# Cross-attention on one core: the second set of scores computed with the keys stationary, in place of transposing the probabilities

### What does this kernel compute?

```python
q = heads(hidden_states @ W_q)
k_t = heads(text_ehs @ W_k)
v_t = heads(text_ehs @ W_v)
scores_t = jnp.einsum('bhsd,bhtd->bhst', q, k_t) * attn_scale
probs_t = jax.nn.softmax(scores_t, axis=-1)
text_out = jnp.einsum('bhst,bhtd->bhsd', probs_t, v_t)
...
attn_scores = jnp.einsum('bhsd,bhnd->bhsn', q, k_ip) * attn_scale
qsem = jnp.einsum('bhst,bte->bhse', probs_t, text_ehs)
qsem = _l2norm(qsem)
ip_n = _l2norm(ip_ehs)
sem = jnp.einsum('bhse,bne->bhsn', qsem, ip_n)
...
fused = attn_scores + SEM_SCALE * sem
probs_ip = jax.nn.softmax(fused, axis=-1)
probs_ip = probs_ip * spatial_mask[None, None, :, None]
ip_out = jnp.einsum('bhsn,bhnd->bhsd', probs_ip, v_ip)
...
out = text_out + IP_SCALE * ip_out
out = out @ W_out + b_out
out = out + residual
```

### What does the change do?

A unit is now two heads by all 256 queries, still 10 a batch. The probabilities are no longer transposed. The scores are computed a second time with the keys stationary and the queries moving, which gives them transposed in the bank `stP`; four more rows of the stacks (`NM_AT` to `DEPTH`) carry the negated row maxima in two parts, so that the exponential of ScalarE on `stP` writes `probT` at once. For these rows the maxima of half a batch (5 units) are split by VectorE, transposed by TensorE into the same bank `stP`, copied by ScalarE and moved into the stack by a transfer, so the second scores follow the first by 6 to 8 positions. In each position TensorE does piece, scores of unit s+2, products of unit s-7, transposed scores of unit s-6. The pieces have another order, all take their turn in the bank by one count, and there is one more pass at the end (range(-2, B + 3)). In the set-up, weights and inputs are loaded in fewer transfers, each with a semaphore of its own, and the one-off work is ordered differently; this part is left out below.

```diff
-HU = 4
-UNITS = H // HU * QB
+UNITS = PAIRS
 ALL = B * UNITS
...
-KQ = 4
-Q01, K_ROWS, K_TRANSPOSED, Q2 = range(KQ)
-BACK = 5
 PARTS = 3
-NORM_HEADS = ((0, 12), (12, H))
-NORMS = len(NORM_HEADS)
+RES = P // QUAD
+PAIR_AT = [m * RES + r for r in range(RES) for m in range(KC) if m * RES + r < PAIRS]
+FIRST = [sum(1 for p in PAIR_AT if p % RES < r) for r in range(RES + 1)]
+HALF = UNITS // 2
+NM_ROWS = 2 * 2 * HALF
+NM_AT = PARTS * QUAD
+DEPTH = PARTS * QUAD + 4
+NORM_POSITIONS = (FIRST[2], UNITS)
+NORMS = len(NORM_POSITIONS)
+Q01, Q2, K_ROWS, K_TRANSPOSED, VG, PIP, TILE2, TILES01, OUT0, OUT1 = range(10)
+PIECES = [(K_ROWS, 1), (K_TRANSPOSED, 1), (OUT1, -3), (Q01, 2), (PIP, -2), (TILE2, -2), (TILES01, -2),
+          (VG, 1), (OUT0, -2), (Q2, 2)]
+PASSES = range(-2, B + 3)
+BANK_ORDER = [(piece, b + off) for b in PASSES for piece, off in PIECES if 0 <= b + off < B]
+NUMBER = {key: n for n, key in enumerate(BANK_ORDER)}
...
-        qs = [sb(f"qs{i}", [P, PAIRS, S], f32r) for i in range(2)]
-        ks = [sb(f"ks{i}", [P, PAIRS, 2 * T_ALL], f32r) for i in range(2)]
-        rhs = [sb(f"rhs{i}", [T, H // 2, BLK]) for i in range(2)]
+        qs = [sb(f"qs{i}", [DEPTH, PAIRS, S], f32r) for i in range(2)]
+        ks = [sb(f"ks{i}", [DEPTH, PAIRS, 2 * T_ALL], f32r) for i in range(2)]
+        rhs = [sb(f"rhs{i}", [T, PAIRS, BLK]) for i in range(2)]
         vbd = [sb(f"vbd{i}", [H * N_IP, 2, C], f32r) for i in range(2)]
-        negmax = sb("negmax", [P, 2, HU])
-        prob = sb("prob", [P, 4, HU, T])
-        probT = sb("probT", [T, 2, HU, P])
-        yp = sb("yp", [P, HU, T])
+        nm = sb("nm", [P, 2, QB, 2, HALF])
+        nm_parts = sb("nm_parts", [P, 2, QB, NM_ROWS])
+        nmT = [sb(f"nmT{i}", [NM_ROWS, S], f32r) for i in range(2)]
+        prob = sb("prob", [P, UNITS, QB * 2, T])
+        probT = sb("probT", [T, 2, 2, S])
+        yp = sb("yp", [P, QB * 2, T])
...
+            def max_rows(b, g):
+                if not is_batch(b):
+                    return
+                sp.wait_ge(nmT_ready, 2 * b + g + 1)
+                sp.dma_start(qs[b % 2][NM_AT:DEPTH, HALF * g:HALF * (g + 1), :].bitcast(f32),
+                             nmT[g][:].bitcast(f32)).then_inc(nm_in[g], 16)
...
+            def max_transposes(b, g):
+                if not is_batch(b):
+                    return
+                pe.wait_ge(nm_split, 2 * b + g + 1)
+                wait(pe, probT_ready, UNITS * b + HALF * g + HALF - 7)
+                for q in range(QB):
+                    last = tr(stP[0:NM_ROWS, q * P:(q + 1) * P], nm_parts[:, g, q, :], ident[:])
+                last.then_inc(nm_mm, 1)
+            def scores_transposed(b, u):
                 if not is_unit(b, u):
                     return
-                pe.wait_ge(exp_done, UNITS * b + u + 1)
+                if u % HALF == 0:
+                    pe.wait_ge(nm_in[u // HALF], 16 * (b + 1))
+                if b == 0 and u == 0:
+                    pe.wait_ge(max_columns, 2)
                 wait(pe, probT_ready, UNITS * b + u)
-                for h in range(HU):
-                    last = tr(transP[0:T, h * P:(h + 1) * P], prob[:, (2 * par + u) % 4, h, :], ident[:])
-                last.then_inc(trans_mm, 1)
-            def products(b, par, u):
+                for h in range(2):
+                    last = mm(stP[0:T, h * S:(h + 1) * S], ks[b % 2][:, u, h * T_ALL:h * T_ALL + T],
+                              qs[b % 2][:, u, :], start=True, stop=True)
+                last.then_inc(st_mm, 1)
+            def products(b, u):
                 if not is_unit(b, u):
                     return
...
                     pe.wait_ge(g_spread, b + 1)
                 pe.wait_ge(probT_ready, UNITS * b + u + 1)
                 wait(pe, zlo_done, UNITS * b + u - 1)
-                for h in range(HU):
-                    r = h % 2
-                    last = mm(yP[u % 2][:, h // 2, r * YW:(r + 1) * YW], probT[:, u % 2, h, :],
-                              rhs[par][:, u // QB * 2 + h // 2, r * ZW:r * ZW + YW], start=True, stop=True)
+                for q in range(QB):
+                    for h in range(2):
+                        last = mm(yP[u % 2][:, q, h * YW:(h + 1) * YW], probT[:, u % 2, h, q * P:(q + 1) * P],
+                                  rhs[b % 2][:, PAIR_AT[u], h * ZW:h * ZW + YW], start=True, stop=True)
                 last.then_inc(y_mm, 1)
...
+            for b in PASSES:
+                for s in range(UNITS):
+                    piece, off = PIECES[s]
+                    bank_piece(piece, b + off)
+                    if b == -2 and s == 3:
+                        ip_keys()
+                    if b == -1 and s == 1:
+                        ip_values()
+                    if b == -1 and s == 3:
+                        ip_spread()
+                    scores(*unit(b, s + 2))
+                    if s % HALF == HALF - 1:
+                        max_transposes(b, s // HALF)
+                    products(*unit(b, s - 7))
+                    if s % HALF == HALF - 1 and is_batch(b):
+                        pe.wait_ge(nmT_ready, 2 * b + s // HALF + 1)
+                    scores_transposed(*unit(b, s - 6))
...
+            def exp_unit(b, u):
                 if not is_unit(b, u):
                     return
-                act.wait_ge(trans_mm, UNITS * b + u + 1)
+                act.wait_ge(max_done, UNITS * b + u + 1)
+                wait(act, yp_done, UNITS * (b - 1) + u + 1)
+                if u == 0:
+                    wait(act, fused_done, b - 2)
+                sc = scoresP[u % 2][:, 0:2 * QB * T_ALL].rearrange("p (k t) -> p k t", t=T_ALL)
+                copy(heads_of(sip[b % 3], u),
+                     sc[:, :, T:T_ALL].rearrange("p (q h) n -> p q h n", q=QB))
+                for k in range(2 * QB):
+                    last = nc.scalar.activation(prob[:, u, k, :], sc[:, k, 0:T], ACT.Exp,
+                                                bias=nm[:, u // HALF, k // 2, k % 2, u % HALF:u % HALF + 1])
+                last.then_inc(exp_done, 1)
+            def max_rows(b, g):
+                if not is_batch(b):
+                    return
+                act.wait_ge(nm_mm, 2 * b + g + 1)
+                wait(act, nm_in[g], 16 * b)
+                copy(nmT[g][:], stP[0:NM_ROWS, 0:S]).then_inc(nmT_ready, 1)
+            def exp_transposed(b, u):
+                if not is_unit(b, u):
+                    return
+                act.wait_ge(st_mm, UNITS * b + u + 1)
                 wait(act, y_mm, UNITS * b + u - 1)
-                copy(probT[:, u % 2, :, :], transP[0:T, :].rearrange("t (h s) -> t h s", h=HU)
-                     ).then_inc(probT_ready, 1)
-            def exp_unit(b, par, u):
-                if not is_unit(b, u):
-                    return
-                act.wait_ge(max_done, UNITS * b + u + 1)
-                wait(act, yp_done, UNITS * b + u - 3)
-                if u == 0:
-                    wait(act, fused_done, b - 1)
-                sc = scoresP[u % 2][:, 0:HU * T_ALL].rearrange("p (h t) -> p h t", h=HU)
-                copy(sip[par][:, slot(u), :], sc[:, :, T:T_ALL])
-                for h in range(HU):
-                    last = nc.scalar.activation(prob[:, (2 * par + u) % 4, h, :], sc[:, h, 0:T], ACT.Exp,
-                                                bias=negmax[:, u % 2, h:h + 1])
-                last.then_inc(exp_done, 1)
...
+                nc.scalar.activation(probT[:, u % 2], stP[0:T, :].rearrange("t (h s) -> t h s", h=2),
+                                     ACT.Exp).then_inc(probT_ready, 1)
...
+            BEFORE_EXP = (PIP, TILE2, TILES01)
+            for b in PASSES:
+                for s in range(UNITS):
+                    piece, off = PIECES[s]
+                    if piece in BEFORE_EXP:
+                        bank_piece(piece, b + off)
+                    if s == 0:
+                        split_x(b + 2)
+                    exp_unit(*unit(b, s + 1))
+                    if s % HALF == HALF - 1:
+                        max_rows(b, s // HALF)
+                    if piece not in BEFORE_EXP:
+                        bank_piece(piece, b + off)
+                    exp_transposed(*unit(b, s - 6))
+                    if s == 1:
+                        ip_exp(b - 2)
+                    if s == (1 if b == -2 else 8):
+                        split_context(b + 2)
...
+                    v.memset(ks[i][NM_AT:DEPTH, :, 0:T_ALL].bitcast(f32), 0.0)
+                    last = v.memset(ks[i][NM_AT:DEPTH, :, T_ALL:].bitcast(f32), 1.0)
+                last.then_inc(max_columns, 1)
+                dve.wait_ge(max_columns, 1)
+                for i in range(2):
+                    v.memset(ks[i][NM_AT:NM_AT + 2, :, 0:T_ALL].bitcast(f32), 1.0)
+                    last = v.memset(ks[i][NM_AT:NM_AT + 2, :, T_ALL:].bitcast(f32), 0.0)
+                last.then_inc(max_columns, 1)
+            def row_max(b, u):
+                if not is_unit(b, u):
```

(209 more changed lines are left out.)

691 lines of the change are left out of this document (302 added, 389 removed).

### What does the profiler show before the change?

The page is one execution under the profiler, slowest core; times in us unless marked ns, Lnnn a source line. Parts: engine busy times, 40 slices in busy tenths (PEclk is TensorE's granted clock), DMA queues, the critical chain, the costliest instruction groups (busy, mean ns, idle before and its releaser), DMA issues.

```text
span 964.4 us, 25215 instructions
## 1 busy us (share of the span) xinstructions
PE 919.0 (95%) x7210; PEld 894.3 (93%) x7210; DVE 799.1 (83%) x3972; ACT 732.5 (76%) x2569; POOL 609.5 (63%) x552
## 2 busy tenths in 40 slices
PE   5679999999999999999999999999999999999994
PEld 4579999999999999999999999999999999999883
DVE  3749888888888888888888888888888888888882
ACT  2368888788788887888888788788877878888760
POOL 2537676666776766667676666767666667676441
PEclk9779999999999999999999999999999999999995
DMA  7255444545444444544455445345454544543300
GB/s 221 64 128 141 121 124 124 126 124 138 115 115 122 129 126 121 137 115 121 120 122 129 126 128 143 97 122 129 121 129 121 140 111 115 128 122 102 95 29 28
DMA packets 112286, 114.97 MB, mean 119 GB/s; under 512 B 16194, under 2 KB 105236, under 8 KB 112148
## 3 DMA queue, kind: packets, MB, share of 16 engines
q1 hardware_dynamic: 111620, 113.18, 46.3%
q10 hardware_dynamic: 528, 0.17, 0.1%
HBM read 41.53 MB, written 10.81 MB: 54 GB/s over the span
## 4 chain that ended last, share of the span: by engine, by line
PE 90%; DVE 4%; SPq 2%; ACT 1%; DMA 1%; POOL 1%; issue 1%; ACTq 0%; DVEq 0%; POOLq 0%
PE yP L480 30%; PE sharedP L353 22%; PE transP L467 14%; PE scoresP L456 7%; PE sharedP L425 5%; PE sharedP L397 2%; PE sharedP L395 2%; PE sharedP L431 2%; PE sharedP L399 2%; SPq L280 2%; DMA y_both<-in_wvi 1%; PE sharedP L380 1%; DVE yp L759 1%; PE sharedP L417 1%; ACT prob L623 1%
## 5 line engine op out<-in xcount | busy, mean ns | idle before, releaser
L480 PE MATMUL yP<-rhs,probT 116*128 116x138 f32 x2560 | 354.8, 281 | 0.0
L623 ACT ACTIVATE prob<-scoresP,negmax 128x116 f32<-128x116 f32 x1280 | 354.3, 371 | 0.0
L759 DVE SCALAR_TENSOR_TENSOR yp<-yP,prob 128x116 f32<-128x116 f32 x1280 | 278.4, 273 | 80.0 <-PE yP L480 79.8
L480 PEld LDWEIGHTS yP<-rhs,probT 116*128 116x128 f32 x2560 | 323.1, 190 | 0.0
L989 POOL TENSOR_TENSOR rnorm<-norm2c,expo 128x24 f32<-128x24 f32 x64 | 225.3, 3521 | 54.9 <-DVE norm2c L802 54.9
L746 DVE TENSOR_REDUCE negmax<-scoresP 128x4 f32<-128x464 f32 x320 | 202.6, 633 | 19.2 <-PE scoresP L456 12.8
L609 ACT COPY probT<-transP 116x512 f32<-116x512 f32 x320 | 190.8, 596 | 31.2 <-PE transP L467 31.2
L467 PE MATMUL transP<-ident,prob 128*116 128x128 f32 x1280 | 193.6, 274 | 0.7 <-ACT probT L609 0.4
L467 PEld LDWEIGHTS transP<-ident,prob 128*116 128x116 f32 x1280 | 141.2, 135 | 4.0 <-issue 1.8
L456 PE MATMUL scoresP<-ks,qs 128*128 128x240 f32 x640 | 136.8, 296 | 7.3 <-ACT prob L623 4.0
L938 POOL TENSOR_TENSOR clo<-cT,cvhi 128x480 fp32r<-128x480 f32 x32 | 39.7, 1240 | 136.4 <-ACT cvhi L602 136.4
(11 more groups left out here) (126 smaller groups left out, 1781.5 us busy)
## 6 DMA issues: line engine op xcount, KB each, us to landing
qs<-qhi SPq DMA_DIRECT2D x128, 96.0 KB, 2.2
ks<-kdhi SPq DMA_DIRECT2D x128, 90.0 KB, 2.2
xn_both<-in_x SPq DMA_DIRECT2D x32, 320.0 KB, 4.8
out_y<-y_both SPq DMA_DIRECT2D x32, 320.0 KB, 5.0
xT<-in_xt SPq DMA_DIRECT2D x32, 256.0 KB, 3.0
qs<-qhi SPq DMA_DIRECT2D x128, 64.0 KB, 2.1
cT<-in_ctxt SPq DMA_DIRECT2D x32, 240.0 KB, 3.0
ks<-kdhi SPq DMA_DIRECT2D x128, 60.0 KB, 2.0
```

The lines of the kernel that those rows point to most:

```text
L480: last = mm(yP[u % 2][:, h // 2, r * YW:(r + 1) * YW], probT[:, u % 2, h, :], rhs[par][:, u // QB * 2 + h // 2, r * ZW:r * ZW + YW], start ...
L623: last = nc.scalar.activation(prob[:, (2 * par + u) % 4, h, :], sc[:, h, 0:T], ACT.Exp, bias=negmax[:, u % 2, h:h + 1])
L759: last = v.scalar_tensor_tensor(yp[:, h, :], yP[u % 2][:, h // 2, at:at + T], 1.0, prob[:, (2 * par + u) % 4, h, :], ALU.mult, ALU.mult, a ...
```

### What were the times without the change?

| | |
|---|---|
| time, median of 3 runs | 966.32 us (964.59 to 967.01) |
| time of the profiled execution | 966.16 us |
| its span | 964.4 us |
| PE busy | 919.0 us (95%) |
| PEld busy | 894.3 us (93%) |
| DVE busy | 799.1 us (83%) |
| ACT busy | 732.5 us (76%) |
| POOL busy | 609.5 us (63%) |
| share of TensorE in the chain that ended last | 90% |
| mean granted TensorE clock | 0.977 of full speed |

### What did the forecast say?

TensorE, busy 299.83 of 300 us, was taken to set the pace. Saving 0.7 us a batch after waits, with pipeline and set-up terms, gave 966 - 22 + 10 - 9 = 945 us, 8 times in 10 between 915 and 982 us.

### What happened to the run time?

Change in run time: +8.8%.

The changed kernel takes 1051.54 us (1049.71 to 1051.68, 4 runs) against 965.8 us: a ratio of 1.0883, 95% interval 1.0864 to 1.0903. It is 85.7 us slower; 945 us was forecast.

What follows compares the result with a forecast made beforehand.

Steps and rivals of the forecast that it cites:

- The work taken from TensorE: Per unit, four transposes (0.44 us) out, two transposed score products (0.24 us) in; with the maxima's transposes, 1.6 us less a batch.
- TensorE would go on setting the pace: Steady part: TensorE is busy 299.83 of 300 us, so all its saved work lies on the path, less some waits.
- waits of 0.9 us a batch: TensorE's new waits, up to 1.7 us a batch, taken as 0.9 against 1.6 saved, leaving 0.7 us a batch.
- the one before the piece that follows the keys: TensorE waits 0.6 us while ScalarE ends its last step, does the exponentials and empties the keys' bank: 2.3 against 1.7 us.
- the one for the copied maxima: Position of the prompt's transposes: TensorE waits about 0.7 us for the copied maxima, with the exponentials ahead of it.
- the one of the last position: Last position of a batch: TensorE waits some 0.4 us.
- little slack: VectorE (260 of 300 us) and ScalarE (245) have little slack; in the slower case they add 0.5 us a batch.
- The ends: Outside the steady part: 10 us more for filling and draining, 9 us back from the set-up.
- longer pipeline: Second scores six positions later and one more pass may cost 10 us in filling and draining.
- shorter set-up: The shorter set-up at the start may give 9 us back.
- The way to a slower kernel: Waits add up in full, and VectorE and ScalarE add 0.5 us a batch: 985 us; chance of slower 0.23.

### Why was the prediction wrong?

The forecast was 945 us, 22 us faster, and the kernel became 85.7 us slower.

**The work taken from TensorE.** The prediction took off 0.20 us a unit for four transposes against two products, less 0.44 us a batch for the maxima: 1.6 us a batch. TensorE's own work fell from 27.5 to 26.5 us a batch, by 1.0. The mechanism was right. A part of the saving is missing because the first product after a wait takes about 0.1 us longer to the next start (0.25 us against 0.15 for the first of the output piece), and the changed kernel has more waits.

**That TensorE would go on setting the pace, with waits of 0.9 us a batch.** This is the step that failed. The waits are 4.0 us a batch, against 0.4 before. The prediction named three, 1.7 us in full: the one before the piece that follows the keys (0.6 forecast, 0.5 measured), the one for the copied maxima (0.7 forecast, 0.4 measured), and the one of the last position (0.4, as forecast). These came out about as reasoned, 1.3 us together. The rest, about 2.8 us, has no term in the sum: 1.5 us for VectorE to empty the output piece, 0.8 us for `probT` in two positions, and 0.5 us in small ones. VectorE entered only as "little slack".

**The main cause.** VectorE's two small products of the image probabilities (`fscale` and `pip`), ahead of the emptying of the output piece, run into GpSimd's two long products that spread the keys, and take 0.83 and 1.40 us where they took 0.20 and 0.33. The bank comes free 1.5 us late and TensorE waits as long, in 29 of the 32 batches. With the two long GpSimd products left out the time fell from 1051.5 to 1004.6 us: this is 47.0 of the 85.7 us. In the kernel before, the image probabilities ended (at 487.9 us in one batch) before the long products began (491.4), and this order of VectorE against GpSimd was moved by the change, though no line of either product is new. The Trainium skill, page "SBUF — State Buffer", section "Who interferes with whom", says that a VectorE instruction with two SBUF inputs contends with a GpSimd instruction that reads SBUF; the same page's "Summary: rules for kernel authors" says that the one that issues second is blocked fully until the first has finished. The rows agree: `pip`, started at 507.53, ended 0.2 us after the GpSimd product that ran from 507.40 to 508.75, and the reciprocal, with one input, kept its 0.40 us beside the other long product.

**The other 38.8 us.** Without the two long GpSimd products a steady batch takes 28.9 us, 1.0 more than before, which is some 30 us in all; the rest, some 10 us, stands at the two ends. In the steady part waits of 2.5 us a batch remain, against 0.4 before, less the 1.0 us of work won. They stand at ScalarE's hand-overs: `probT`, the keys, the copied maxima. The edits of VectorE's and GpSimd's lists, with TensorE's order kept, left those in positions 1 and 2 unchanged to the hundredth or two, so VectorE doesn't set them there. Taking the transposed scores ahead of the products, which lets ScalarE work under the products, did not win them: with the long GpSimd products left out it gave 1012.6 us against 1004.6, because the exponentials then waited for VectorE, busy without a gap for 14 us. A part of that row was again a delay beside GpSimd: VectorE's making of the blocks for `rhs`, a copy and two products, took 2.8 us in it, against 1.9 in the changed kernel. With the blocks moved out of the row, six positions later, where they took 1.0 us, the time was 982.9 us. So ScalarE's late end and VectorE's row of heavy positions may each hide the other, or VectorE's delay beside GpSimd may be most of the second; no run separates these. The one that was to tell how the 38.8 us divide (the blocks moved, the change's order on TensorE kept) gave 1048.0 us, because the moved products met a third long GpSimd product. The cost of the maxima's path by itself was not tried.

**The ends.** The prediction took them as +10 us for the longer pipeline and -9 for the shorter set-up. What is left of the time after 32 steady batches is 74 us before and 75 us after, which fits their sum; but this is in part a matter of counting, for the last three batches are without the collision. The first exponential of the image scores came 15.4 us later, and the two terms were not measured apart.

**The way to a slower kernel.** The prediction named one: all three waits in full and 0.5 us a batch for VectorE and ScalarE, 985 us. It had the right kind and about a fifth of the size.

### What carries over to other kernels?

When a change moves work on TensorE, write down for every engine, position by position, what stands ahead of each hand-over, and sum all of them and not only the one that is busiest: with VectorE at 87% and ScalarE at 82% of the stretch, one late emptying of a shared bank costs its full length. Look at which two-input VectorE instructions will fall beside long GpSimd products after the move; a 0.3 us instruction there became 1.4 us. An experiment that moves VectorE's work, or TensorE's, moves it against GpSimd too: read the lengths of the moved instructions before calling the experiment a test of one thing. And a cure that wins nothing alone is not refuted if a second limit may lie just behind it.

### What did the runs show of the hardware?

- A VectorE product of two SBUF tensors that starts during a GpSimd product on SBUF tensors ended about 0.06 to 0.2 us after it: `pip` 1395 ns on the mean against 324, `fscale` 827 against 199, the block products 1.66 us for two against 0.30 us. Even the kernel before had this in its blocks: 632 ns each on the mean.
- GpSimd's power (128x24, 4.16 us, also two SBUF tensors) did not hold VectorE up: the two block products ran inside it in 0.30 us. By the rule of the Trainium skill's page "SBUF — State Buffer", section "Who interferes with whom", they would wait for its end; here the measurement decides.
- The same move of the block products, with GpSimd's long products for the keys left out, gave 29.7 us where TensorE did the transposed scores ahead of the products, and cost 43.5 us where it did them behind; the blocks stood 0.3 us apart against GpSimd's next product. The steady batches repeat the same phase, so such a collision comes in nearly every one: `pip` was long in 29 of 32.
- An exponential of 116x512 from PSUM costs ScalarE what the copy costs, 604 against 596 ns.
